# Group matmuls of two chunks at a time over six banks, and the sixth product unsplit

**Trace summary.** The page is one execution under the profiler, slowest core; times in us unless marked ns, Lnnn a source line. Parts: engine busy times, 40 slices in busy tenths (PEclk is TensorE's granted clock), DMA queues, the critical chain, the costliest instruction groups (busy, mean ns, idle before and its releaser), DMA issues.

```text
span 146.6 us, 2266 instructions
## 1 busy us (share of the span) xinstructions
PE 142.1 (97%) x823; PEld 104.9 (72%) x823; DVE 124.0 (85%) x119; ACT 99.7 (68%) x169; POOL 26.9 (18%) x52
## 2 busy tenths in 40 slices
PE   6999999999999999999999999999999999999993
PEld 3234546678687767767786877777686999999992
DVE  3487968899999999998999999999958599999500
ACT  3134325966878894788849598676999999976301
POOL 8000450410341404405032240124000000000000
DMA  4999999695788779685969778424000001000101
GB/s 141 313 369 409 333 365 281 247 321 169 242 248 338 186 311 278 200 318 136 347 138 352 230 230 280 170 72 126 22 0 0 7 0 72 0 4 0 36 0 36
DMA packets 10058, 26.85 MB, mean 183 GB/s; under 512 B 2732, under 2 KB 5804, under 8 KB 8256
## 3 DMA queue, kind: packets, MB, share of 16 engines
q1 hardware_dynamic: 7712, 22.57, 46.2%
q0 software_dynamic: 2336, 4.15, 9.2%
HBM read 23.09 MB, written 0.52 MB: 161 GB/s over the span
## 4 chain that ended last, share of the span: by engine, by line
PE 94%; DMA 3%; DVE 1%; issue 0%; ACT 0%
PE x_acc L613 24%; PE p_acc L666 14%; PE x_acc L628 8%; PE x_acc L627 8%; PE x_acc L626 8%; PE turned L652 5%; PE x_acc L642 3%; DMA x_in<-x_rows 3%; PE out_acc L687 3%; PE x_acc L689 3%; PE x_acc L688 3%; PE x_acc L687 3%; PE out_acc L689 3%; PE out_acc L688 3%; PE x_acc L620 1%; PE x_acc L618 1%
## 5 line engine op out<-in xcount | busy, mean ns | idle before, releaser
L347 ACT ACTIVATE z_high<-z 128x1024 fp32r<-128x1024 f32 x26 | 27.5, 1058 | 20.2 <-DVE z L479 20.0
L479 DVE TENSOR_TENSOR z<-x_in 128x1024 f32<-128x1024 f32 x29 | 35.2, 1223 | 3.6 <-PE x_acc L613 1.6
L498 DVE TENSOR_TENSOR z_low<-z,z_high 128x1024 fp32r<-128x1024 f32 x26 | 31.4, 1222 | 0.0
L315 POOL DMA_DIRECT2D s_tile<-sq_high x28 | 14.4, 519 | 73.1 <-DVE sq_low L509 38.9
L613 PE MATMUL x_acc<-z_whole,w_whole 128*128 128x512 f32 x50 | 25.6, 623 | 0.1
L370 ACT ACTIVATE p<-p_acc 128x320 f32<-128x320 f32 x64 | 22.6, 444 | 0.0
L541 DVE TENSOR_TENSOR p_low<-p,late 128x1024 fp32r<-128x1024 f32 x18 | 21.0, 1221 | 1.5 <-ACT late L404 1.4
L666 PE MATMUL p_acc<-blocks,x1t 64*128 64x160 f32 x256 | 21.7, 309 | 0.0
L628 PE MATMUL x_acc<-z_high,w_low 128*128 128x512 f32 x52 | 20.4, 392 | 0.0
L627 PE MATMUL x_acc<-z_low,w_high 128*128 128x512 f32 x52 | 20.4, 391 | 0.0
L626 PE MATMUL x_acc<-z_high,w_high 128*128 128x512 f32 x52 | 20.3, 390 | 0.0
(11 more groups left out here) (66 smaller groups left out, 210.9 us busy)
## 6 DMA issues: line engine op xcount, KB each, us to landing
x_in<-x_rows SPq DMA_DIRECT2D x14, 1024.0 KB, 5.7
w_in<-w SPq DMA_DIRECT2D x13, 192.0 KB, 6.0
s_tile<-sq_high POOLq DMA_DIRECT2D x28, 72.0 KB, 2.6
x_in<-x_rows SPq DMA_DIRECT2D x2, 768.0 KB, 6.5
blocks<-x_groups SPq DMA_DIRECT2D x64, 20.0 KB, 2.7
x_sq<-x_squares POOLq DMA_DIRECT2D x4, 256.0 KB, 6.6
s_tile<-sq_low POOLq DMA_DIRECT2D x14, 72.0 KB, 5.8
landed<-w SPq DMA_DIRECT2D x2, 256.0 KB, 5.5
```

The source lines that it names most:

```text
L347: act.activation(z_high[:, tiles, :], z[:, tiles, :], ACT.Copy).then_inc(high_done[s], 1)
L479: dve.tensor_tensor(to, second, first, ALU.mult).then_inc(product_done[s], 1)
L498: dve.tensor_tensor(z_low[:, tiles, :], z[:, tiles, :], z_high[:, tiles, :].bitcast(F32), ALU.subtract).then_inc(low_done[s], 1)
```

**Old kernel.**

- median of 3 runs: 148.84 us (148.76 to 149.42)
- the profiled execution: its time: 148.66 us
- the profiled execution: its span: 146.6 us
- mean granted TensorE clock: 1.0 of full speed
- busy: PE, PE weight load, DVE, ACT, POOL: 97%, 72%, 85%, 68%, 18%
- chain that ended last, by engine: PE 94%, DMA 3%, DVE 1%
- TensorE's waits listed: 1.5 us for the first zeros, 0.4 us for the first weights

**Computes.**

```python
x = x_emb                                   # (512, 39, 16)
for W in (W0, W1):                          # (128, 39*39), (128, 128*39)
    last = x.shape[1]
    inter = (x[:, :, None, :] * x_emb[:, None, :, :]).reshape(B, last * F, D)
    x = jnp.einsum('bid,hi->bhd', inter, W)
    outs.append(x.sum(axis=-1))
return jnp.concatenate(outs, axis=-1)       # (512, 256)
```

**Change tried.** The groups of a chunk are no longer done in the chunk two behind. In every odd chunk c, the groups of chunks c-3 and c-2 are done together, over six banks: the four of before, with three groups each instead of two, and for the last two groups the bank of the turned tile and one more. The last two groups wait for the copy of the turned tile of c-1. `x1t` has three buffers, and ScalarE copies the turned tile between the two high parts. The sixth product is one float32 matmul in every chunk; its high and low parts on ScalarE and VectorE are gone. The squares of later pieces are formed in other chunks, and after the loop the groups of chunks 14 and 15 are done together.

```diff
-        x1t = sb("x1t", [P, CW])
+        x1t = sb("x1t", [P, 3, CW])
-        p_acc = [ps(f"p_acc{n}", [P, CW])[:, 0:2 * GW] for n in range(GROUPS)]
+        p_acc = [ps(f"p_acc{n}", [P, CW])[:, 0:3 * GW] for n in range(4)]
+        def p_part(pair, n):
+            last, half = n // 2, n % 2
+            spare = out_acc0 if pair + 1 < CHUNKS // 2 else x1_acc[1]
+            bank = p_acc[n] if n < 4 else (turned, spare)[half][:, 0:2 * GW]
+            return bank, range(3 * last, min(3 * last + 3, 2 * GROUPS)), half
...
             for c in range(2, CHUNKS):                      # ScalarE
                 x1_to_sbuf(c - 1)
-                if split_sixth(c):
-                    high_sixth(c)
                 if c + 1 < CHUNKS:
                     high(c + 1, 0)
+                    turned_to_sbuf(c - 1)
                     high(c + 1, 1)
                 else:
+                    turned_to_sbuf(c - 1)
                     late_p_to_high(0)
-                    late_p_to_high(1)
-                turned_to_sbuf(c - 1)
-                for g in range(GROUPS):
-                    p_to_sbuf(c - 2, g)
+                if c % 2 == 1:
+                    p_to_sbuf((c - 3) // 2)
-                if c % PER_PIECE == 2 and c // PER_PIECE + 1 < PIECES:
-                    square(c // PER_PIECE + 1)
+                if c in SQUARED_AT:
+                    square(SQUARED_AT.index(c) + 1)
             x1_to_sbuf(CHUNKS - 1)
+            late_p_to_high(1)
             late_w1_to_high(1)
-            for g in range(GROUPS):
-                p_to_sbuf(CHUNKS - 2, g)
             turned_to_sbuf(CHUNKS - 1)
...
                     product(c + 1, 0)                       # VectorE
-                    if split_sixth(c):
-                        low_sixth(c)
                     product(c + 1, 1)
...
+            def groups_of_two(pair):                        # TensorE
+                pe.wait_ge(turned_out, 2 * pair + 2)
+                pe.wait_ge(blocks_loaded[pair % 2], 16 * GROUP * (pair // 2 + 1))
+                if pair >= 1:
+                    pe.wait_ge(p_out, P_PARTS * pair)
+                for last in range(P_PARTS // 2):
+                    halves = [p_part(pair, 2 * last + half) for half in range(2)]
+                    if last == 2:
+                        pe.wait_ge(turned_out, min(2 * pair + 3, CHUNKS))
+                        if pair + 1 == CHUNKS // 2:
+                            pe.wait_ge(x1_out, CHUNKS)
+                    for at, g in enumerate(halves[0][1]):
+                        c, cols = 2 * pair + g // GROUPS, slice(g % GROUPS * P, (g % GROUPS + 1) * P)
+                        for bank, _, half in halves:
+                            rows = slice(half * P // 2, (half + 1) * P // 2)
+                            mm = pe.matmul(bank[:, at * GW:(at + 1) * GW], x1t[rows, c % 3, cols],
+                                           blocks[rows, :, c % SLOTS, g % GROUPS, :], start=True, stop=True)
...
                 turn_x1(c - 1)
-                groups(c - 2, 0)
-                groups(c - 2, 2)
+                if c % 2 == 1:
+                    groups_of_two((c - 3) // 2)
                 pairs(c, 2)
                 squares(c)
-            groups(CHUNKS - 2, 0)
-            groups(CHUNKS - 2, 2)
             layer1(0)
             turn_x1(CHUNKS - 1)
             layer1_late(0)
             layer1_late(1)
-            groups(CHUNKS - 1, 0)
-            groups(CHUNKS - 1, 2)
+            groups_of_two(CHUNKS // 2 - 1)
```

More of the change, by code:

```diff
@@ L28 @@
 SLOTS = 4
+P_PARTS = 6
 ROWS = 4
@@ L48 @@
 SQ_PARTS = 3
+SQUARED_AT = (2, 4, 8, 10)
 W1_PARTS = 13
@@ L103, in build @@
         w0_whole = sb("w0_whole", [P, FULL - SPLIT, H])
-        w0_sixth_high = sb("w0_sixth_high", [P, H], F32R)
-        w0_sixth_low = sb("w0_sixth_low", [P, H], F32R)
         with nc.sbuf_tensor("w1_low", [P, F * H], F32R) as w1_low:
@@ L134, in build @@
         z_whole = sb("z_whole", [P, 2, FULL - SPLIT, CW])
-        sixth_high = sb("sixth_high", [P, CW], F32R)
-        sixth_low = sb("sixth_low", [P, CW], F32R)
         s_tile = sb("s_tile", [P, 2, CW], F32R)
         x1 = sb("x1", [P, CW])
-        x1t = sb("x1t", [P, CW])
+        x1t = sb("x1t", [P, 3, CW])
         blocks = sb("blocks", [P, IN_HALF, SLOTS, GROUPS, FO])
@@ L146, in build @@
         turned = ps("turned", [P, CW])
-        p_acc = [ps(f"p_acc{n}", [P, CW])[:, 0:2 * GW] for n in range(GROUPS)]
-        out_acc = [ps("out_acc0", [P, CW])[:, 0:HALF], x1_acc[0][:, 0:HALF]]
+        p_acc = [ps(f"p_acc{n}", [P, CW])[:, 0:3 * GW] for n in range(4)]
+        out_acc0 = ps("out_acc0", [P, CW])
+        out_acc = [out_acc0[:, 0:HALF], x1_acc[0][:, 0:HALF]]
         zeros_ready = sem("zeros_ready")
@@ L178, in build @@
         low_done = [sem(f"low_done{s}") for s in range(2)]
[L179 to L182, removed]
         step_done = [sem(f"step_done{s}") for s in range(4)]
@@ L207, in placed @@
             return (c - k) // 2
-        def split_sixth(c):
-            return c >= WHOLE_PAIRS and (c - WHOLE_PAIRS) % 2 == 0
+        def p_part(pair, n):
[3 more added lines that the diff above has]
+            return bank, range(3 * last, min(3 * last + 3, 2 * GROUPS)), half
         def late_w1(part):
@@ L238, in fill_blocks @@
                 if pair >= 2:
-                    sp.wait_ge(p_done, GROUPS * 2 * (pair - 1))
+                    sp.wait_ge(p_done, P_PARTS * (pair - 1))
                 first = pair % 2 * 2
@@ L286, in _ @@
                     load_w1(c - 2)
-            sp.wait_ge(p_out, GROUPS * CHUNKS)
+            sp.wait_ge(p_out, P_PARTS * CHUNKS // 2)
             sp.dma_start(out[0:H, :], p[:, F, :]).then_inc(stored, 16)
@@ L347, in high @@
                 act.activation(z_high[:, tiles, :], z[:, tiles, :], ACT.Copy).then_inc(high_done[s], 1)
[L349 to L352, removed]
             def x1_to_sbuf(c):
@@ L361, in turned_to_sbuf, with p_to_sbuf @@
                 act.wait_ge(x1_turned, c + 1)
[L362 to L371, removed]
+                if c >= 3:
+                    act.wait_ge(p_done, P_PARTS * ((c - 3) // 2 + 1))
+                act.activation(x1t[:, c % 3, :], turned[:, :], ACT.Copy).then_inc(turned_out, 1)
+            def p_to_sbuf(pair):
+                for n in range(P_PARTS):
+                    bank, groups, half = p_part(pair, n)
+                    act.wait_ge(p_done, P_PARTS * pair + n + 1)
+                    first = 2 * GROUPS * pair + groups.start
+                    to = p[:, :, first * GROUP:(first + len(groups)) * GROUP]\
+                        .rearrange("p j (g r b) -> p j g r b", r=2, b=IN_HALF)[:, :, :, half, :]
+                    act.activation(to, bank.rearrange("p (g b j) -> p j g b", j=FO, b=IN_HALF), ACT.Copy)\
+                        .then_inc(p_out, 1)
             def split_w0(part):
@@ L419, in _ @@
                 x1_to_sbuf(c - 1)
-                if split_sixth(c):
-                    high_sixth(c)
-                if c == 2:
-                    act.wait_ge(w0_summed, 3)
-                    act.activation(w0_sixth_high[:, :], w0_whole[:, 1, :], ACT.Copy).then_inc(sixth_weights_high, 1)
                 if c + 1 < CHUNKS:
                     high(c + 1, 0)
+                    turned_to_sbuf(c - 1)
                     high(c + 1, 1)
                 else:
+                    turned_to_sbuf(c - 1)
                     late_p_to_high(0)
-                    late_p_to_high(1)
-                turned_to_sbuf(c - 1)
-                if c == 2:
+                if c == 3:
                     act.wait_ge(weights_low, 4)
                     act.wait_ge(step_done[1], WHOLE_PAIRS)
-                for g in range(GROUPS):
-                    p_to_sbuf(c - 2, g)
+                if c % 2 == 1:
+                    p_to_sbuf((c - 3) // 2)
                 if c + 2 == CHUNKS:
                     late_w1_to_high(0)
-                if c % PER_PIECE == 2 and c // PER_PIECE + 1 < PIECES:
-                    square(c // PER_PIECE + 1)
+                if c in SQUARED_AT:
+                    square(SQUARED_AT.index(c) + 1)
             x1_to_sbuf(CHUNKS - 1)
+            late_p_to_high(1)
             late_w1_to_high(1)
-            for g in range(GROUPS):
-                p_to_sbuf(CHUNKS - 2, g)
             turned_to_sbuf(CHUNKS - 1)
@@ L451, in _ @@
             late_p_to_high(5)
-            for g in range(GROUPS):
-                p_to_sbuf(CHUNKS - 1, g)
+            p_to_sbuf(CHUNKS // 2 - 1)
             for part in range(6, LATE_PARTS):
                 if part == LATE_HALF:
-                    act.wait_ge(p_out, GROUPS * CHUNKS)
+                    act.wait_ge(p_out, P_PARTS * CHUNKS // 2)
                 late_p_to_high(part)
@@ L499, in low @@
                                   ALU.subtract).then_inc(low_done[s], 1)
[L501 to L504, removed]
             def low_squares(piece):
@@ L609, in pairs @@
                             pe.wait_ge(product_done[s], 1)
```

(11 more changed lines are left out.)

**After the run.** New time over old: 1.027, so slower.

The changed kernel takes 152.62 us (median of 4 runs, 152.13 to 153.93); the kernel before, timed beside it, 148.80 us. The ratio is 1.027, 95% interval 1.0221 to 1.032: slower.

A forecast was written before the change was run, and what follows sets the result against it. TensorE was taken to bound the loop, with 94% of the chain of waits. From 148.8 us, minus 2.3 net savings, plus 4.5 loop waits, plus 1.3 tail gave 152.3, lowered to 151.8 us for overlapping waits; range 148.3 to 153.8.

The forecast's parts named there:

- eight visits to the groups instead of sixteen: TensorE in the loop: halving the separate visits to the group matmuls saves 3.4 us.
- sixth product whole in seven chunks: TensorE in the loop: whole sixth product takes 2.05 us against 1.89 split, 0.16 us in seven chunks, plus 1.1 us.
- waits in the loop: New TensorE waits for VectorE and ScalarE: about 0.5 us per even/odd pair, 0.7 more in two pairs, about plus 4.5 us.
- wait in the tail: After the loop: six larger evictions take 2.7 us against 1.41 for four, ahead of the seventh late part, plus 1.3 us.
- The savings: TensorE's group visits: each separate visit has about 0.43 us of overhead, and sixteen become eight, minus 3.4 us.
- The wait for the low half: Even chunks: without groups TensorE would come at 104.1 for VectorE's first low half, ending near 104.3, and wait 0.2 us.
- The wait for the copy of the turned tile: Odd chunks: last third of the groups reached near 109.3, copy there near 109.55; VectorE's product some 0.7 us late.
- The other side: Loop: ScalarE and VectorE keep up over two chunks, no new wait, 2.3 us gain remains, 146.5 us; chance of faster 0.14.
- The last step of the prediction: Whole kernel: waits that partly hide each other bring the sum of 152.3 us to a likeliest 151.8 us.

**Why the prediction was right, with three of its terms mis-sized.**

The change makes the kernel slower, 152.62 against 148.80 us, because TensorE, which was never held up in the loop, now waits for VectorE and ScalarE there. The even chunks, which have no groups any more, have become too short for what these engines must do between a free tile and its next use: product (VectorE), high half (ScalarE), low half (VectorE). The proof is the run in which VectorE formed and subtracted only one tile of each two for six odd chunks, with TensorE's matmuls unchanged and the squares' subtractions in the long odd chunks: 148.44 us, and 12.80 us for two chunks instead of 13.37 or 13.96. Below, "relieved" means that run. It shortens both VectorE's total work and the chain, and no run parts the two. The trace speaks for the chain: in three even chunks read closely VectorE stood idle for 0.57 to 1.17 us until TensorE freed a tile, and had no pause between the products and the low halves from there.

The sum behind it, from the starts of the turnings of x1 (four transposes on TensorE, once a chunk):

| term | predicted | by the runs |
|---|---|---|
| eight visits to the groups instead of sixteen | -3.4 us | 13.23 - 12.80 = 0.43 us a pair: -3.4 |
| sixth product whole in seven chunks | +1.1 us | 13.23 - 13.07 = 0.16 us each: +1.1; alone 1.24 in the median |
| waits in the loop | +4.5 us | 2.6 + 1.9 + 0.4 = +4.9 |
| wait in the tail (after the loop) | +1.3 us | 0.6 + 0.2 = +0.8 |

**The savings.** The prediction put the overhead of each separate visit at about 0.43 us: 0.2 from the gap between the 1.29 us that a visit took and the 1.07 us of its columns, and 0.2 for entering and leaving. That held in the sum. With the whole sixth product alone a pair of chunks took 13.23 us; with the groups of two as well and VectorE relieved, 12.80. So the batching itself works as a saving on TensorE. The Trainium skill, page "TensorEngine Tiling (Array Packing)", section "Key Properties", says that a change of the tiling mode, and not merely of the tile, drains TensorE. These group matmuls use 64 rows among ones of 128, and by that rule fewer visits mean fewer drains. The 0.43 us of the traces fit it, but no run here separates a drain from the rest of the overhead.

**The wait for the low half.** The prediction had TensorE come too early for VectorE's first low half in an even chunk, by 0.2 us. The mechanism was right and the term too small: an even step (from one turning to the next) takes 5.55 us and relieved 5.12, so 0.43 us, in six chunks 2.6 us. The first even step, 5.50 us, adds a further 0.4 by the same measure; no run relieved that one. Leaving the groups away shortens an even chunk by 1.5 us (6.63 to 5.12), as was taken. What was left out is what follows the low half: in the changed kernel's trace it ends at about 81.7 us, TensorE starts at 81.83, and from its first matmul to the second it takes 0.30 us instead of 0.23. In that trace the low half (from 80.54) stood behind VectorE's product of the next two tiles (from 79.32), not behind its own high half, which was done by 80.34. Forming the low half first could therefore gain some 0.2 us there (an estimate from these starts; not tried).

**The wait for the copy of the turned tile.** The prediction had VectorE start the odd chunk's product some 0.7 us late and the copy behind it arrive about 0.25 us after TensorE wanted it, 0.7 more where VectorE first subtracts the high half of the squares. The ordinary odd step is 7.82 us against 7.68 relieved, 0.14 us in three chunks. There the last third of the groups begins on time, but from its first matmul to the next pair it takes 0.23 us (73.57 to 73.80) where the relieved run takes 0.13. The two steps with the subtraction are 8.41, 0.73 us. Together 1.9 us. With the two subtractions moved into odd chunks these steps fell to about 7.8 us, and the stretch from the second turning to the fifteenth by 1.25 us. Here the order of events was right and the ordinary case half as dear as thought. The errors on both waits nearly cancel: a pair was expected to lose 0.5 us and loses 0.57.

**The tail.** After the loop `p` is multiplied in 18 late parts, each with a high part from ScalarE and a low part from VectorE. The prediction said that the six last evictions, longer than the four of before, hold up the seventh part by their whole extra time, 1.3 us. This term was too large. The evictions do take longer, 2.4 us in the changed kernel (125.62 to 128.06) against 1.3 in the one before (121.14 to 122.40), and they do hold up the seventh part. But the prediction gave that part hardly any slack. In the kernel before, its low part, the first of the two below, was ready at about 124.7 us, and TensorE came to it at 125.36:

```profile
123.52 2.36 DVE L541 TENSOR_TENSOR p_low<-p,late 128x1024 fp32r<-128x1024 f32 x2
...
125.36 0.28 PE L687 MATMUL out_acc<-late 128*128 128x256 f32 x1
```

That is 0.7 us of slack, of which TensorE's start after a low part takes some 0.1, so 1.2 us of extra eviction cost 0.6. With the evictions put behind the ninth part the stretch from the last turning to the end became 0.6 us shorter in the trace; the medians, 151.01 and 150.75 us, are too noisy to show it. The other 0.2 us are small waits that no list shows: at the start of the second and the fifth late part TensorE's matmuls are 0.16 to 0.20 us apart, where they are 0.12 in the kernel before.

**The other side.** The predicted alternative was that VectorE's spare time averages out over two chunks and 146.5 us remain. Over two chunks VectorE does have spare time (79% busy over the span), but its work for the next chunk can't begin until TensorE frees the tile (hence the idle 0.57 to 1.17 us), and so spare time of the long chunk does not help the short one.

The terms add up to 3.4 us, and the two traces, without the landing of the first weights, differ by 3.44. That the forecast sum of plus 3.5 came so near is in part luck. By the predicted prices the low half would have cost some 1.4 us in seven even chunks, where it cost 3.0, and the copy some 2.9, where it cost 1.9; the tail was put 0.5 too high. The last step of the prediction took another 0.5 us off for waits that hide each other; no run shows such hiding, and it led away from the measured time.

**What to carry to other kernels.**

Bunching TensorE's side work into every second step saves its entry and exit, but it makes the other steps shorter by the whole of that work. Before doing it, lay the longest chain of other engines from "tile freed" to "next use" beside the short step, not beside the average. If the chain is longer, either bunch less, or give the other engines a second buffer so that their work can start a step earlier (not tried here). Count what stands ahead in the same engine's queue too: here the low half stood behind a second product. Small pieces of other engines' work, such as the squares' subtractions, belong in the long steps; moving them was worth 1.25 us of the trace.

**What the runs showed that was not expected.**

The list of waits understates a wait that falls behind a pipelined matmul. In the changed kernel it gives 1.0 us for six waits on the low half, 0.16 us in an even chunk read closely, whereas the even steps are 0.43 us longer than undisturbed ones. The matmul ahead of that wait is recorded as 0.79 us long and covers most of the rest. The step from one turning to the next, compared with a run without the wait, gives the true size.

The landing of the first weights differs from profile to profile: TensorE's wait for them was 0.2 us in the profile of the run with the sixth product split again, 0.4 before, 2.5 in the changed kernel, and 2.7 in the relieved run. It moves a single time by more than some of the effects here, so the stretches after it are the better measure.
